# Dense products that nobody reads at the end and inside of a transformer's stages, with late loads, the mask and the value bias moved

## The chip, the cores and the metric

One core of a Trainium2 chip runs the whole program in one launch. The metric is the device time in microseconds (us), taken as the median of the runs shown. TensorE is written PE (PEld is its weight load), VectorE DVE, ScalarE ACT, GpSimd POOL, and SyncE SP; SP issues the transfers here.

## The reference

Four sequences of 512 tokens with 128 features pass twelve stages in float32. Each stage is `x = layernorm(x + stage(x))`, without a learned scale. The stages are: a mamba block of four layers; a cross attention to a context of 77 rows with 16 heads of 8 features and a mask (x0); a mixture of eight experts, two to a token, with a capacity (MoE); then, in each sequence on its own, a local attention, an MLP of the context, a grouped MLP, a lightning attention of 16 heads, a cross attention with biases (x2), a shared MoE, an attention that keeps the 64 highest scores of each row (sparse), a cross attention with biases and an output bias (x3), and a linear layer with the signs of its weights. The parts of the cross attentions that the change touches:

```python
# x0
scores = einsum('bhqd,bhkd->bhqk', q, k) / sqrt(8)
scores = where(mask[:, None, :, :] == 0, -1e9, scores)
attn = softmax(scores)
out = einsum('bhqk,bhkd->bhqd', attn, v) @ W_O
# x2, x3
q, k, v = x @ Wq.T + bq, ctx @ Wk.T + bk, ctx @ Wv.T + bv
out = softmax-attention(q, k, v) @ Wo.T      # x3: + bo
```

The rows of a softmax sum to one, so a bias of v passes through the attention unchanged.

## The kernel before, in words

All tokens stay in SBUF for the whole program as `env.X`, 16 tiles of 128 tokens by 128 features. `program` (L2391) loads them, runs `mamba` over all of it, then a loop of four passes with `enter_batch` (L614) and the masked `cross_attention` (L645), then `moe` (L893) over all 16 tiles, then `load_late` (L1096), and then a second loop of four passes, which this text calls the late loop. Each of its passes takes one sequence through the nine stages that are left. Behind the late loop SP stores all of `env.X` with one transfer (L2459) and waits for it.

Each stage is one block or a few: in a block every engine has a program of its own, engines wait for each other by semaphores, and an `all_engine_barrier` ends the block. No planner sets the order; the order within an engine is the order of the calls in the source.

A stage of the late loop ends in the same way. `normalise` (L543, on DVE) adds the residual, takes the statistics, waits for ScalarE's root and writes the normalised tile of each 128 tokens. `turn_tokens` (L566, on PE) first issues four dense products that nobody reads by way of `keep_busy` (L560), and then waits for each tile and transposes it; `std_and_turn` (L576, on ACT) takes the root and copies the transposed tokens to `XT`, which the next stage reads. `keep_busy` is a product of 128 rows by 256 float32 columns into a bank that is overwritten later.

`cross_attention` works in four chunks of 128 queries. PE computes keys and queries; ScalarE copies both out of their banks, adding the biases in x2 and x3 (the keys go to `kt`); DVE spreads the keys by head (`kb`, a product with the head mask). For each chunk PE multiplies queries and keys in three groups of heads (462, 462 and 308 columns, L698). In x0 DVE then multiplies the scores of a group by the mask as 0 and 1 (L835) and adds a penalty (L836); both mask tensors are made by DVE at the beginning from the integers that SP loads. DVE takes the maximum and subtracts it, ScalarE exponentiates, PE turns the exponentials (L723) and weighs the values with them (L734), DVE divides, PE turns the result (L742), ScalarE copies it (`ot`, L795) and PE projects it (L744). The values are a product of context and weights in ten pieces; in x2 and x3 a product of one row adds the bias to each piece (`one_row` with `rows`, L710), and DVE then spreads the values by head (L859).

`moe` has a first block (gates, choice of experts, counts; SP issues the loads of the gates and of expert 0 and then waits for that expert), then blocks over the experts whose results DVE adds up in `acc`, which a memset has cleared (L974), and a last block in which `finish_layer_norm` (L519) forms X + acc, its statistics, and writes the 16 tiles, all on DVE. `load_late` has two blocks: in the first SP issues 18 loads of weights of the late loop (L1112) and waits for them all; in the second SP issues three more, and DVE casts what they bring to 16 bits (L1133 to L1135).

`grouped_mlp` (L1371) begins with the layer norm of its own input, so PE waits there for DVE. `sparse_attention` (L1634) has a part that projects and finds the kept entries of queries, keys and values, and then goes through the 16 heads in four groups `m` of four: `score` builds score blocks, `contest` compares entries and counts (its result is read by DVE, which makes 0 and 1 of it as `won`), `before` and `seen` sum these into ranks, `value` computes weighted values and `weigh` sums them, each for blocks `jt` of 128 keys. Two halves of a group (2m and 2m+1) follow each other. `sign_linear` (L2280) is the last stage; its `normalise` writes into `env.X`.

The products that nobody reads, as they are issued before:

```python
    keep_busy(t, banks[0], weights, 4)
    for c in range(TB):
        t.wait_ge(sm["xn"], c + 1)
```

Of the kernel before, what the change touches and what calls it, by code (L numbers as in the profile page):

```python
# [637 lines left out]
def leave_batch(nc, env, w, b):  # L638
    with nc.Block() as block:
        @block.vector  # L640
        def _(v):
            v.tensor_copy(env.X[:, bass.ds(b * TB, TB), :], w.X[:, :, :])


def cross_attention(nc, env, w, pre, b, scale, masked, biased, out_bias):  # L645
# [12 lines left out]
    last = pre == "x0"  # L658
    X, XT, ps = w.X, w.XT, w.ps
    with ExitStack() as ctx:  # L660
        sb = lambda n, s, t=F32: ctx.enter_context(nc.sbuf_tensor(pre + n, s, t))
        kt = sb("k_t", [P, SK])
# [14 lines left out]
        s = semaphores(nc, ctx, LN_SEMS + "proj empty cx kt q vb kb sc dd ex pt pte pv on ot ote y mk")  # L677
        psS, psT, psV, psO, psY = ps[0:3], ps[3:5], ps[5], ps[6], ps[7]
        with nc.Block() as block:
# [8 lines left out]
            def _(t):  # L688
                t.matmul(psS[0][:, 0:SK], wt[:, 1, :], w.ctxT[:, :], start=True, stop=True).then_inc(s["proj"], 1)
                t.matmul(psS[1][:, :], wt[:, 0, :], XT[:, :], start=True, stop=True).then_inc(s["proj"], 1)  # L690
                def scores(c):
# [4 lines left out]
                    for g in range(NG):  # L696
                        n = (GH[g + 1] - GH[g]) * SK
                        t.matmul(psS[g][:, 0:n], qt[:, c * P:(c + 1) * P],  # L698
                                 kb[:, GH[g]:GH[g + 1], :].rearrange("p h n -> p (h n)"),
                                 start=True, stop=True).then_inc(s["sc"], 1)  # L700

                def values():

                    t.wait_ge(s["cx"], 1)
                    for x in range(NW):
                        out, at = psT[x // 4][:, (x % 4) * P:(x % 4 + 1) * P], x * P % KP
                        ins = t.matmul(out, cx[:, :, :].rearrange("p a n -> p (a n)")[:, at:at + P], wt[:, 2, :],
                                       start=True, stop=not biased)
                        if biased:
                            ins = t.matmul(out, env.one_row[0:1, :], rows[0:1, 0, :], start=False, stop=True)  # L710
# [27 lines left out]
                def project(c):  # L738
# [6 lines left out]
                    if out_bias:  # L745
                        ins = t.matmul(psY[:, c * P:(c + 1) * P], env.one_row[0:1, :], rows[0:1, 1, :],
# [12 lines left out]
                if not last:  # L759
                    turn_tokens(t, s, X, ps[0:2], env.ident, env.weights["x0"])  # L760

            @block.scalar
            def _(a):
                a.wait_ge(s["empty"], 1)
                a.activation(cx[:, :, 0:SK], w.ctxT[:, None, :].broadcast_to([P, 3, SK]), ACT.Copy).then_inc(s["cx"], 1)
                a.wait_ge(s["proj"], 1)
                if biased:
                    a.activation(kt[:, :], psS[0][:, 0:SK], ACT.Identity, bias=cols[:, 1:2]).then_inc(s["kt"], 1)
                else:
                    a.activation(kt[:, :], psS[0][:, 0:SK], ACT.Copy).then_inc(s["kt"], 1)  # L770
# [20 lines left out]
                def o_out(c):  # L791
# [3 lines left out]
                    a.activation(ot[:, c % 2, :], psO[:, 0:P], ACT.Copy).then_inc(s["ote"], 1)  # L795
# [1732 lines left out]
```

## Time and profile before

| | |
|---|---|
| median of 3 runs | 4128.93 us (4125.3 to 4130.37) |
| the profiled execution's own time | 4126.82 us |
| its span, first to last instruction | 4125.0 us |
| mean granted clock of TensorE | 0.798 |
| busy: PE / PEld / DVE / ACT / POOL | 3297.8 / 1650.3 / 2529.4 / 1505.3 / 992.3 us |
| mamba | 12 to 1171 us |
| four passes of x0 | 1172 to 1406 us, 58.8 each |
| MoE and late loads | 1407 to 1706 us |
| late loop | four passes of 604.2 us from 1706 on |

Within a pass of the late loop: local attention 89 us, context MLP 4.6, grouped MLP 20, lightning 80, x2 41.9, shared MoE 13, sparse 251, x3 45.6, sign 4.2. Busy time is the time in which an engine had an instruction in work; where two stages follow each other through a barrier, an engine's share in the whole span says little about what a stage waits for. PEclk is the clock that TensorE was granted, as a share of its full 2.4 GHz, so 0.50 is 1.2 GHz. In lists by time a row gives the start, the busy time, the engine, the line, the operation, output and inputs, the number of instructions drawn together, and in brackets the idle time of the engine ahead of it with what ended it.

### The profile page before, as it was taken

The page shows a single profiled execution, that of the slowest core. Times are in us where ns is not written, and L with a number is a line of the kernel's source. Part 1 is how long each engine was busy: PE and PEld are TensorE (multiplying, and loading weights), DVE is VectorE, ACT ScalarE, POOL GpSimd, SP SyncE. Part 2 cuts the span into 40 slices and gives each one's busy share as a digit, 9 for nine tenths or more (in the row PEclk, how much of TensorE's full clock was granted, in tenths as well). Part 3 has the DMA queues.
Part 4 walks back from the last instruction along what each step waited for, and adds up shares of the span by engine and source line. Part 5 has one row for each costly group of instructions (what it writes and reads, how often), then busy time and mean ns, then how long its engine had stood idle before and what let it go on. Part 6 is the DMA issues. An engine that isn't in the chain of part 4 may idle for free. (4 is left out here: it accounts for less than half of the span.)

```text
span 4125.0 us, 46540 instructions
## 1 busy us (share of the span) xinstructions
PE 3297.8 (80%) x17236; PEld 1650.3 (40%) x17236; DVE 2529.4 (61%) x3767; ACT 1505.3 (36%) x2293; POOL 992.3 (24%) x585
## 2 busy tenths in 40 slices
PE   5788888888767699579788689798688798688797
PEld 1222222222235476344345345245345255345345
DVE  1888888888967533555655555655544654645654
ACT  3444444444422233131533222443222443223442
POOL 1666666666610000020300030300020300210200
PEclk8888888888866699779668788678788678788677
DMA  1000000000000000300000200000200000200000
GB/s 48 1 0 12 1 1 12 1 1 1 1 4 2 14 18 17 115 1 1 1 1 1 86 1 1 0 1 1 86 1 1 1 1 1 86 1 1 1 1 11
DMA packets 21830, 54.83 MB, mean 13 GB/s; under 512 B 7358, under 2 KB 12961, under 8 KB 19566
## 3 DMA queue, kind: packets, MB, share of 16 engines
q1 hardware_dynamic: 21614, 51.97, 3.4%
q8 instruction: 134, 2.20, 0.2%
q14 instruction: 82, 0.67, 0.1%
HBM read 50.91 MB, written 1.05 MB: 13 GB/s over the span
## 5 line engine op out<-in xcount | busy, mean ns | idle before, releaser
L238 POOL TENSOR_TENSOR mamba_states<-mamba_states,mamba_c_of_state 128x1024 f32<-128x1024 f32 x256 | 601.3, 2353 | 394.9 <-DVE mamba_states L203 394.9
L203 DVE TENSOR_TENSOR_SCAN mamba_states<-mamba_da,bank 128x1024 f32<-128x1024 f32 x256 | 584.8, 2284 | 7.9
L285 ACT ACTIVATE mamba_da<-bank 128x1022 f32<-128x1022 f32 x256 | 261.5, 1022 | 572.8 <-PE bank L392 450.1
L380 PE MATMUL bank<-mamba_dtu,mamba_selectors 32*128 32x512 f32 x1024 | 377.9, 741 | 54.9 <-DVE mamba_states L203 54.9
L165 DVE TENSOR_TENSOR bank<-bank,mamba_b_of_state 128x1024 f32<-128x1024 f32 x256 | 311.7, 1218 | 153.2 <-PE bank L380 152.2
L392 PE MATMUL bank<-mamba_dt,mamba_a_of_state 32*128 32x512 f32 x1024 | 380.7, 736 | 3.7 <-ACT mamba_da L285 3.7
L2225 DVE SCALAR_TENSOR_TENSOR sa_exp<-bank,sa_exp 128x1024 f32<-128x1024 f32 (+3 forms) x128 | 105.2, 822 | 149.9 <-PE bank L1917 149.8
L808 POOL MEMSET x3context_t_three_times<- 128x9 f32 x4 | 0.4, 105 | 817.4 <-POOLq L2277 817.4
L380 PEld LDWEIGHTS bank<-mamba_dtu,mamba_selectors 32*128 32x128 f32 x1024 | 102.8, 209 | 214.1 <-DVE mamba_states L203 116.6
L2217 DVE TENSOR_SCALAR sa_won<-bank 128x1024 f16<-128x1024 f32 x128 | 153.8, 1219 | 48.6 <-PE bank L1858 48.4
L1560 DVE TENSOR_TENSOR lt_decayed<-bank,lt_decay 128x1024 f32<-128x1024 f32 (+3 forms) x128 | 104.9, 824 | 114.4 <-PE bank L1494 114.4
L407 PE MATMUL bank<-mamba_states,mamba_selectors 128*32 128x512 f32 x1024 | 171.2, 750 | 1.9 <-POOL mamba_states L238 1.9
L2044 ACT ACTIVATE sa_won<-bank 128x1024 f16<-128x1024 f32 x128 | 128.2, 1027 | 101.8 <-PE bank L1858 101.1
L2062 ACT ACTIVATE sa_exp<-bank 128x1024 f32<-128x1024 f32 (+3 forms) x128 | 90.1, 704 | 174.9 <-PE bank L1890 132.2
L1296 POOL TENSOR_TENSOR la_products<-la_products 128x512 f32<-128x512 f32 x64 | 81.2, 1269 | 263.1 <-DVE la_products L1333 263.1
L1086 DVE SCALAR_TENSOR_TENSOR moe_acc<-bank,combine_w_pair,moe_acc 128x128 f32<-128x128 f32 x128 | 44.9, 351 | 161.7 <-PE bank L1050 151.8
L429 PE MATMUL bank<-mamba_xn_t,mamba_w_conv 128*128 128x512 f32 x256 | 131.2, 638 | 14.6 <-ACT mamba_before_silu L315 12.8
L1890 PE MATMUL bank<-sa_q_rows,sa_k_rows 32*128 32x256 f32 (+3 forms) x512 | 137.5, 622 | 0.0
L1289 POOL MEMSET la_k_padded<- 128x32 f32 x4 | 0.5, 124 | 556.4 <-POOLq L635 556.4
L1037 PE MATMUL bank<-moe_x_t,moe_w 128*128 128x512 f32 x256 | 121.2, 621 | 16.1 <-PEq L1090 11.3
L1069 ACT ACTIVATE moe_h_t<-bank,moe_b 128x512 f32<-128x512 f32 x128 | 88.0, 687 | 113.3 <-PE bank L1037 112.8
L1050 PEld LDWEIGHTS bank<-moe_w,moe_h_t 128*128 128x128 f32 x1024 | 118.7, 192 | 13.4 <-issue 13.2
(480 smaller groups left out, 6822.8 us busy)
## 6 DMA issues: line engine op xcount, KB each, us to landing
lt_decay<-in_lt_decay SPq DMA_DIRECT2D x4, 4096.0 KB, 16.1
gm_w<-in_gm_w SPq DMA_DIRECT2D x8, 1024.0 KB, 5.8
moe_w<-in_moe_w SPq DMA_DIRECT2D x18, 256.0 KB, 2.7
lt_wq<-in_lt_wq SPq DMA_DIRECT2D x4, 1024.0 KB, 18.4
mamba_w_x_and_taps<-in_mamba_taps SPq DMA_DIRECT2D x4, 640.0 KB, 3.9
lt_rope<-in_lt_rope SPq DMA_DIRECT2D x4, 512.0 KB, 17.0
lt_wo<-in_lt_wo SPq DMA_DIRECT2D x4, 512.0 KB, 20.5
mamba_w<-in_mamba_w SPq DMA_DIRECT2D x4, 404.0 KB, 4.3
```

What stands on the lines that cost most here:

```text
L165: v.tensor_tensor(psU(g), psU(g), Bn[:, task % 2, None, :].broadcast_to([P, 2, S]), ALU.mult)\
L203: v.tensor_tensor_scan(hs[:, g % RH, :, :].rearrange("p f s -> p (f s)"), dA[:, g % RD, :, :].rearrange("p f s -> p (f s)"), psU(g).rearra ...
L238: p.tensor_tensor(h, h, Cn[:, task % 2, None, :].broadcast_to([P, 2, S]), ALU.mult).then_inc(s["m_hc"], 1)
L285: a.activation(dA[:, i % RD, :, 1:S], psA[:, :, 1:S], ACT.Exp).then_inc(s["m_da"], 1)
L380: ins = t.matmul(psU(i)[:, j, :], sU[rows, q, :], dtu[rows, k % 2, f, :], start=True, stop=True)
L392: ins = t.matmul(psA[:, j, :], sA[rows, k // B % 2, f, q, :], dt[rows, k % 2, f, :], start=True, stop=True)
L407: ins = t.matmul(psY[32 * c:32 * c + 32, :], sG[:, q, :], hs[:, (2 * i + c // 2) % RH, c % 2, :], start=False, stop=(q == 3), skip_group_c ...
L429: ins = t.matmul(psP[:, :], wc[:, l % 2, x, f * P:(f + 1) * P], xn[:, x:x + S], start=(x == 0), stop=(x == K - 1))
L1037: t.matmul(ps[k % 4][:, :], w1[:, x, n, :], XT[:, TB * b:TB * b + TB, :].rearrange("p c n -> p (c n)"), start=True, stop=True).then_inc(s[ ...
L1890: ins = t.matmul(ps[6 + hh][:, 0:width[jt]], kf[r, m, jt * P:(jt + 1) * P], qf[r, m % 2, jt * P:S], start=False, stop=True, skip_group_che ...
L2044: a.activation(won[:, 2 * m % 3, :, x, j, :], bank2(base), ACT.Sign).then_inc(s["wa"], 1)
L2217: v.tensor_scalar(won[:, (2 * m + 1) % 3, :, x, j, :], bank2(base + 2), -1.0, 1.0, ALU.max, ALU.min)\
```

## The change

Six things are altered.

1. `turn_tokens` gets a bank `spare` and issues three more products that nobody reads behind the last transposition. Eight of the nine stages of a pass call it.
2. `cross_attention`: DVE reads the keys from their bank, the copy `kt` goes; the value bias is added by ScalarE when it copies the turned result (`ot`), the one-row products of the values go; the mask is a third set of products on PE, `ident16` by `pen` in bfloat16, which adds -1e30 to the hidden scores in the bank, and L835 and L836 go; two `keep_busy` products stand behind the projections.
3. `moe`: the sum `acc` starts as a copy of X; the last block splits the 16 tiles between DVE and ScalarE and holds the three casts. `load_late` becomes a function without a block, whose 21 loads SP issues in the first block of `moe`; `place_late` allocates the tensors ahead of `moe`.
4. `sign_linear`: SP stores the sequence's tokens in each pass, and the end of the program waits for four such stores.
5. `grouped_mlp` begins with five products that nobody reads.
6. `sparse_attention` gets a `keep_busy` of its own with 16-bit operands and 512 columns: twelve products ahead of the first `before`, three ahead of each `seen` block from the third on, one ahead of `value` blocks 1 to 3 of the second half of a group if another group follows, four ahead of the next group's `before`.

```diff
-def turn_tokens(t, sm, X, banks, ident, weights):
+def turn_tokens(t, sm, X, banks, ident, weights, spare):
...
         if c % 2:
             ins.then_inc(sm["tr"], 1)
+    keep_busy(t, spare, weights, 3)
...
+    HIDDEN = -1e30
-        kt = sb("k_t", [P, SK])
-            mf = sb("mask", [P, TB, SK])
-            pen = sb("penalty", [P, TB, SK])
+            pen = sb("penalty", [P, TB, SK], BF16)
+            ident16 = sb("identity16", [P, P], BF16)
...
                 t.matmul(psS[1][:, :], wt[:, 0, :], XT[:, :], start=True, stop=True).then_inc(s["proj"], 1)
+                keep_busy(t, psY, wt, 2)
...
-                        t.matmul(psS[g][:, 0:n], qt[:, c * P:(c + 1) * P],
+                        ins = t.matmul(psS[g][:, 0:n], qt[:, c * P:(c + 1) * P],
                                  kb[:, GH[g]:GH[g + 1], :].rearrange("p h n -> p (h n)"),
-                                 start=True, stop=True).then_inc(s["sc"], 1)
+                                 start=True, stop=not masked)
+                        if masked:
+                            t.wait_ge(s["pen"], 1)
+                            ins = t.matmul(psS[g][:, 0:n], ident16[:, :],
+                                           pen[:, c:c + 1, :].broadcast_to([P, GH[g + 1] - GH[g], SK]), start=False, stop=True)
+                        ins.then_inc(s["sc"], 1)
...
-                                       start=True, stop=not biased)
-                        if biased:
-                            ins = t.matmul(out, env.one_row[0:1, :], rows[0:1, 0, :], start=False, stop=True)
+                                       start=True, stop=True)
...
-                a.wait_ge(s["proj"], 1)
-                if biased:
-                    a.activation(kt[:, :], psS[0][:, 0:SK], ACT.Identity, bias=cols[:, 1:2]).then_inc(s["kt"], 1)
-                else:
-                    a.activation(kt[:, :], psS[0][:, 0:SK], ACT.Copy).then_inc(s["kt"], 1)
...
-                    a.activation(ot[:, c % 2, :], psO[:, 0:P], ACT.Copy).then_inc(s["ote"], 1)
+                    if biased:
+                        a.activation(ot[:, c % 2, :], psO[:, 0:P], ACT.Identity, bias=cols[:, 2:3]).then_inc(s["ote"], 1)
...
-                v.wait_ge(s["kt"], 1)
-                v.tensor_tensor(kb[:, :, :], kt[:, None, :].broadcast_to([P, H, SK]),
-                                env.head_mask[:, :, None].broadcast_to([P, H, SK]), ALU.mult).then_inc(s["kb"], 1)
+                v.wait_ge(s["proj"], 1)
+                keys = psS[0][:, None, 0:SK].broadcast_to([P, H, SK])
+                own = env.head_mask[:, :, None].broadcast_to([P, H, SK])
+                if biased:
+                    v.scalar_tensor_tensor(out=kb[:, :, :], in0=keys, scalar=cols[:, 1:2], in1=own, op0=ALU.add,
+                                           op1=ALU.mult).then_inc(s["kb"], 1)
...
                 if masked:
+                    v.tensor_copy(ident16[:, :], env.ident[:, :])
                     v.wait_ge(s["mk"], 16)
-                    chain(v.tensor_scalar(mf[:, :, :], mi[:, :, :], 0.0, None, ALU.not_equal))
-                    chain(v.tensor_scalar(pen[:, :, :], mf[:, :, :], -1.0, 1e9 / scale, ALU.add, ALU.mult))
+                    v.tensor_scalar(pen[:, :, :], mi[:, :, :], 0.0, HIDDEN, ALU.is_equal, ALU.mult).then_inc(s["pen"], 1)
...
-                        if masked:
-                            m, q = (x[:, c:c + 1, :].broadcast_to([P, a1 - a0, SK]) for x in (mf, pen))
-                            chain(v.tensor_tensor(d, src, m, ALU.mult))
-                            chain(v.tensor_tensor(d, d, q, ALU.add))
-                            src = d
...
                 load_expert(sp, 0, 0, s["e_ahead"])
+                load_late(sp, env, staged)
                 sp.wait_ge(s["e_ahead"], 64)
...
-                v.memset(acc[:, :, :], 0.0)
+                v.tensor_copy(acc[:, :, :], X[:, :, :])
...
-            finish_layer_norm(block, X, acc, XT, st, mv, sd, rs, NT, env, s["e_chain"], s["e_var"], s["e_sd"], s["e_done"])
+            @block.vector
+            def _(v):
+                chain = Chain(v, s["e_chain"])
+                layer_norm_stats(v, chain, acc, st, mv, NT, s["e_var"])
+                v.wait_ge(env.late_loaded, 16 * (len(LATE_WEIGHTS) + len(staged)))
+                v.tensor_copy(env.sa_half[:, :], staged["sa_half"][:, :])
...
+                v.wait_ge(s["e_sd"], 1)
+                chain(v.reciprocal(rs[:, :], sd[:, :]))
+                v.scalar_tensor_tensor(out=shift[:, :], in0=mv[:, :, 0], scalar=-1.0, in1=rs[:, :], op0=ALU.mult,
+                                       op1=ALU.mult).then_inc(s["e_rs"], 1)
+                for t in range(0, NT, 2):
+                    v.tensor_scalar(X[:, t, :], acc[:, t, :], mv[:, t, 0:1], rs[:, t:t + 1], ALU.subtract, ALU.mult)\
+                        .then_inc(s["e_done"], 1)
...
+                for t in range(1, NT, 2):
+                    a.activation(X[:, t, :], acc[:, t, :], ACT.Identity, scale=rs[:, t:t + 1], bias=shift[:, t:t + 1])
...
+def load_late(sp, env, staged):
+
+    for name in LATE_WEIGHTS:
+        at = tuple(slice(None) for _ in env.w[name].shape)
+        sp.dma_start(env.w[name][at], env.d[name]).then_inc(env.late_loaded, 16)
...
             @block.tensor
             def _(t):
+                keep_busy(t, ps[7], env.weights["x0"], 5)
...
                         if m == 0:
+                            keep_busy(0, 12)
...
+                def keep_busy(p, times):
+
+
+                    if p >= 1:
+                        t.wait_ge(s["se"], TB * p)
+                    for _ in range(times):
+                        t.matmul(ps[4][:, :], won[:, p % 3, 0, 0, 0, 0:P], won[:, p % 3, 1, 0, 0, :], start=True, stop=True)
...
+                    if i >= 2:
+                        keep_busy(max(2 * m - 1, 0), 3)
...
+                        if more and jt:
+                            t.wait_ge(s["se"], TB * (2 * m + 1) + jt)
+                            t.matmul(ps[4][:, :], won[:, (2 * m + 1) % 3, 0, 0, 0, 0:P], won[:, (2 * m + 1) % 3, 1, 0, 0, :],
+                                     start=True, stop=True)
...
                     if more:
+                        keep_busy(2 * m + 2, 4)
                         before(m + 1)
...
+            @block.sync
+            def _(sp):
+                sp.wait_ge(s["xn"], TB)
+                dst = env.out[bass.ds(b, 1), :, :].rearrange("o (c p) n -> p (o c) n", p=P)
+                sp.dma_start(dst, env.X[:, bass.ds(b * TB, TB), :]).then_inc(env.output_stored, 16)
...
-                sp.dma_start(out.rearrange("b (c p) n -> p (b c) n", p=P), env.X[:, :, :]).then_inc(output_stored, 16)
-                sp.wait_ge(output_stored, 16)
+                sp.wait_ge(output_stored, 16 * B)
```

## Rows read from the trace of the kernel before

**Rows 1.** The page, the span in 40 slices, granted clock of TensorE.

```profile
PEclk8888888888866699779668788678788678788677
```

**Rows 2.** Stretches at five stages' beginnings: length, busy of five engines, PEclk, DMA share, GB/s.

```profile
2410.20:2416.30 6.10, 6.06 (x20) 5.06 (x20) 3.13 (x14) 1.27 (x5) 0.00 (x0) 0.50 0.00 0
2419.70:2430.00 10.30, 8.35 (x29) 6.26 (x30) 1.71 (x5) 4.34 (x10) 0.00 (x0) 0.50 0.01 2
2444.40:2450.40 6.00, 5.98 (x11) 3.86 (x12) 0.48 (x1) 1.09 (x2) 0.00 (x0) 0.50 0.00 0
2529.60:2535.80 6.20, 5.33 (x8) 2.41 (x9) 2.35 (x3) 1.41 (x3) 0.20 (x3) 0.50 0.00 0
2578.30:2583.60 5.30, 5.30 (x8) 2.20 (x9) 2.16 (x14) 1.42 (x3) 0.00 (x0) 0.50 0.00 0
```

**Rows 3.** Stretches of the sparse stage, same columns: first scores, group halves, summing.

```profile
2679.00:2696.20 17.20, 13.48 (x88) 8.00 (x86) 4.49 (x8) 4.86 (x7) 0.00 (x0) 0.50 0.00 1
2733.90:2748.10 14.20, 12.45 (x145) 7.70 (x142) 7.69 (x10) 7.08 (x12) 0.00 (x0) 0.98 0.01 1
2748.10:2767.80 19.70, 17.30 (x130) 9.02 (x131) 14.83 (x14) 10.67 (x12) 0.00 (x0) 0.67 0.01 2
2767.80:2775.30 7.50, 7.48 (x90) 3.17 (x92) 1.38 (x2) 0.60 (x1) 0.00 (x0) 0.77 0.01 2
```

**Rows 4.** Stretches, same columns: the masked stage x0, the unmasked stage x2.

```profile
1293.00:1343.60 50.60, 40.25 (x170) 28.52 (x170) 38.47 (x74) 14.72 (x25) 0.23 (x3) 0.70 0.02 3
2529.60:2572.10 42.50, 38.77 (x183) 28.18 (x184) 24.08 (x48) 14.72 (x25) 0.20 (x3) 0.78 0.00 1
```

**Rows 5.** By time, all engines: end of MoE, late loads, first row of the late loop.

```profile
1675.94 2.29 DVE L524 TENSOR_TENSOR moe_x_t<-x_tokens,moe_acc 128x2048 f32<-128x2048 f32 x1 [0.99 <-PEq L1090]
...
1683.32 4.19 DVE L529 TENSOR_SCALAR x_tokens<-moe_x_t,moe_mv,moe_rs 128x128 f32<-128x128 f32 x16
...
1704.31 0.58 DVE L1133 CAST sa_half<-sa_half 128x800 f16<-128x800 f32 x1 [16.80 <-DMA sa_half<-in_sa_half]
...
1706.18 0.27 ACT L631 ACTIVATE late_ctx_t<-context_t 128x77 f32 x1 [23.18 <-PEq L1136]
```

**Rows 6.** By time: MoE's first block, SP's last load and rows of VectorE.

```profile
1409.38 0.43 SPq L932 DMA_DIRECT2D moe_b<-in_moe_b  x1
...
1417.22 0.29 DVE L978 TENSOR_REDUCE gate_z<-bank 128x16 f32<-128x128 f32 x1 [8.20 <-PE bank L953]
...
1428.33 0.37 DVE L1013 TENSOR_TENSOR combine_w<-tile_totals 128x128 f32<-128x128 f32 x1
```

**Rows 7.** Groups by line: count, busy, mean ns of one, idle before.

```profile
L835 DVE TENSOR_TENSOR x0scores<-bank,x0mask 128x462 f32<-128x462 f32 (+1 forms) x48 | 27.9, 582 | 13.2 <-PE bank L698 13.2
L836 DVE TENSOR_TENSOR x0scores<-x0scores,x0penalty 128x462 f32<-128x462 f32 (+1 forms) x48 | 28.3, 589 | 1.6
L1243 PE MATMUL bank<-la_weights_t,la_sel 96*128 96x512 bf16 x128 | 45.3, 441 | 8.2 <-ACT la_weights_t L1282 8.2
```

**Rows 8.** By time, VectorE in stage x2: spreading the values.

```profile
2540.64 0.52 DVE L859 TENSOR_TENSOR x2v_of_chunk<-bank,chunk_heads 128x16 f32<-128x16 f32 x5 [2.27 <-PE bank L710]
```

**Rows 9.** By time, end of the lightning stage and beginning of x2.

```profile
2524.26 1.89 PE L563 MATMUL bank<-x_w 128*128 128x256 f32 x8
2527.31 1.09 PE L571 MATMUL bank<-identity,late_tokens 128*128 128x128 f32 x4 [1.16 <-DVE late_tokens L556]
2528.09 0.74 ACT L589 ACTIVATE late_t<-bank 128x256 f32<-128x256 f32 x2
...
2529.60 0.68 PE L689 MATMUL bank<-late_ctx_t,x_w 128*128 128x77 f32 x2 [1.19 <-PEq L1564]
```

**Rows 10.** TensorE's drain at lightning's end: count, three durations in ns, first and last.

```profile
L1470 PEldq DRAIN  x4: 382/383/383, 1923.9 to 3736.4; - x4
```

**Rows 11.** By time, TensorE in the stretch after the sparse stage's first scores.

```profile
2681.05 0.59 PE L1775 MATMUL bank<-sa_half,sa_q_side_tokens 128*128 128x128 f16 x4 [2.01 <-issue]
```

**Rows 12.** The page, DMA issues: count, KB each, us from issue to landing.

```profile
out<-x_tokens SPq DMA_DIRECT2D x1, 1024.0 KB, 5.1
```

More of the change, by code:

```diff
@@ L885, in load_common @@
         if pre != "x0":
-            env.columns[pre] = sb(pre + "_cols", [P, 2])
+            env.columns[pre] = sb(pre + "_cols", [P, 3])
             loads.append((env.columns[pre][:, :], d[pre + "_cols"]))
-            env.rows[pre] = sb(pre + "_rows", [1, 2, P])
-            loads.append((env.rows[pre][:, :, :], d[pre + "_rows"]))
+        if pre == "x3":
+            env.rows[pre] = sb(pre + "_rows", [1, P])
+            loads.append((env.rows[pre][:, :], d[pre + "_rows"]))
     return loads
@@ new lines, in _ @@
+            @block.scalar
+            def _(a):
+                a.activation(sd[:, 0:1], env.eps[:, 0:1], ACT.Sqrt).then_inc(s["e_done"], 1)
+                a.wait_ge(s["e_var"], 1)
+                a.wait_ge(s["e_done"], 1)
+                a.activation(sd[:, :], mv[:, :, 1], ACT.Sqrt, bias=env.eps[:, 0:1]).then_inc(s["e_sd"], 1)
+                a.wait_ge(s["e_rs"], 1)
+                for t in range(1, NT, 2):
+                    a.activation(X[:, t, :], acc[:, t, :], ACT.Identity, scale=rs[:, t:t + 1], bias=shift[:, t:t + 1])
@@ L1093, in moe, with place_late @@
         nc.all_engine_barrier(sems_to_clear=s["numbers"])
-def load_late(nc, env, ctx):
-    d = env.d
+LATE_WEIGHTS = ("la_w", "la_e", "la_wo", "la_mask", "gm_w", "gm_cols", "gm_row", "sm_gate", "sm_w1", "sm_w2",
+                "sa_w", "sa_wo", "sa_desc", "sa_sel", "sa_cols", "sa_ones", "sl_w", "sl_cols")
+def place_late(nc, env, ctx):
     env.w = {}
-    with ExitStack() as inner:
-        s = semaphores(nc, inner, "late_loaded")
-        with nc.Block() as block:
-            @block.sync
-            def _(sp):
-                names = ("la_w", "la_e", "la_wo", "la_mask", "gm_w", "gm_cols", "gm_row",
-                         "sm_gate", "sm_w1", "sm_w2", "sa_w", "sa_wo", "sa_desc", "sa_sel", "sa_cols", "sa_ones",
-                         "sl_w", "sl_cols")
-                for name in names:
-                    shape = list(d[name].shape)
-                    env.w[name] = ctx.enter_context(nc.sbuf_tensor(name, shape, F32))
-                    at = tuple(slice(None) for _ in shape)
-                    sp.dma_start(env.w[name][at], d[name]).then_inc(s["late_loaded"], 16)
-                sp.wait_ge(s["late_loaded"], 16 * len(names))
-        nc.all_engine_barrier(sems_to_clear=s["numbers"])
@@ L1115, in load_late @@
+    for name in LATE_WEIGHTS:
+        env.w[name] = ctx.enter_context(nc.sbuf_tensor(name, list(env.d[name].shape), F32))
     env.sa_counting = ctx.enter_context(nc.sbuf_tensor("sa_counting16", [P, 2, P], BF16))
@@ L1117, in load_late @@
     env.la_sel16 = ctx.enter_context(nc.sbuf_tensor("la_sel16", [6 * H, 2, P], BF16))
[L1118 to L1136 removed]
+    env.late_loaded = ctx.enter_context(nc.semaphore("late_loaded"))
+def load_late(sp, env, staged):
+    for name in LATE_WEIGHTS:
+        at = tuple(slice(None) for _ in env.w[name].shape)
+        sp.dma_start(env.w[name][at], env.d[name]).then_inc(env.late_loaded, 16)
+    for name, dst in staged.items():
+        at = tuple(slice(None) for _ in dst.shape)
+        sp.dma_start(dst[at], env.d[name]).then_inc(env.late_loaded, 16)
 def load_experts(sp, env, b, sem):
@@ L1524, in _ @@
                 out(NQ - 1)
[L1525 removed]
+                turn_tokens(t, s, X, ps[0:2], env.ident, env.weights["x0"], ps[7])
             @block.scalar
@@ L2405, in program @@
         inputs_loaded, output_stored = (ctx.enter_context(nc.semaphore(n)) for n in ("inputs_loaded", "output_stored"))
+        env.out, env.output_stored = out, output_stored
         with nc.Block() as block:
```

65 lines of the change are left out of this document (24 added, 41 removed).

## The prediction

> **What bounds the kernel now.** I read the page first, for the clock and the engines, then the stretches of the second of the four passes of the late loop (they are alike), then single rows. The page's clock line has TensorE at full clock in the first quarter alone and between 0.6 and 0.9 afterwards [rows 1]; of the two levels that is a mixture of 2.4 and 1.2 GHz. In the late loop TensorE works more than half of most stages, and five short stages begin at 1.2 GHz with TensorE busy nearly all the time [rows 2]: 6.06 + 8.35 + 5.98 + 5.33 + 5.30 = 31.0 us a pass. In the long sparse stage the same holds for the stretch after the first scores, for the second half of each group of heads, and for the summing and weighing after it, while the first half of a group runs at 0.98 [rows 3]. In the masked early stage it is VectorE that leads: 38.47 us busy of 50.60, against 24.08 of 42.50 in the stage of the same shape without a mask [rows 4]. Between MoE and the late loop nothing but loads and a layer norm runs for 30 us [rows 5].
>
> **The change part by part** (a minus is time saved; us of the whole kernel).
>
> *End of MoE and late loads.* Now it takes from 1675.94 to 1706.18 [rows 5], 30.2. The sum with the tokens (2.29) goes, the second block of loads and its casts move forward, and the sixteen 0.26 us tiles (4.19) are split over two engines. What is left: statistics, root and reciprocal from 1678.23 to 1683.32 = 5.1, 0.6 by which the three casts (the widest 0.58) outlast the root, 0.3 for the new shift, eight tiles on ScalarE at some 0.41 = 3.3, one barrier and the entry 1.3: 10.6, so **-19.6**; bounds -17 and -21, by how fast ScalarE's tiles follow each other. The 21 loads move to SP in MoE's first block, behind expert 0's and in front of SP's wait for that expert: at some 0.47 us from one issue to the next (the issue of expert 0's last lasts 0.43) they end near 1409.8 + 10 = 1420, while VectorE keeps that block open to 1428.7 [rows 6]; expert 1's load comes after it. They cost nothing. If they landed late they would delay expert 1, which has half a pair's time to spare. The copy of X into the sum in place of the memset stands in front of a wait of 8.2 for the gates' products [rows 6], which hides it.
>
> *Masked stage.* Two VectorE operations a score group go, 27.9 + 28.3 = 56.2 over four batches [rows 7], 14.0 a batch. In their place TensorE gets one 16-bit product a group: nearest is the 16-bit row of 512 columns, 45.3 us for 128, 0.35 each, so 0.35 x 1232/512 = 0.85 a chunk, 3.4 a batch. TensorE then leads, as in the unmasked stage, which takes 42.5 including 2.1 for a bias that this one lacks: 42.5 - 2.1 + 3.4 = 43.8 against 50.6, 6.8 a batch, **-27**. Bounds: -44 (all of VectorE's time less the products) and -10 (TensorE at half clock). I stay at the unmasked row, since it is the same code. The wait for the mask stands in front of the first of these products alone; behind it on TensorE stand the scores and values, for which VectorE and ScalarE wait. VectorE's one mask operation replaces two, after the keys.
>
> *Value bias.* Ten one-row passes a stage leave TensorE's queue. VectorE waits 2.27 for the last of them [rows 8], so I take 2.1 a stage and eight stages, -17, and -1 for the key copy on ScalarE (the query's path ends later); **-18**, bounds -8 and -34 (half and twice).
>
> *Three products behind the turning products.* Four products take 1.89 [rows 9], so three take 1.3 at full clock. The turning ends at 2528.40, ScalarE's copies at 2528.83, and the next stage begins 0.77 later. TensorE's drain at the end of a block lasts 0.38 [rows 10], to the end of the last turning product: the barrier waits for TensorE's work. The products end at 2529.7, so the barrier moves by 0.87; at half clock they take 2.6, and it moves by 2.2. Eight stages, four passes, one stage in eight at half clock: (7 x 0.87 + 2.2) x 4 = **+33**; bounds +28 and +70. All engines wait for it.
>
> *What the clock gives back in the short stages.* If they begin at 2.4 GHz, half of the 31.0 goes at most. On the path: 1.2 of the context MLP (the rest of its 6.06 are products that nobody reads), 1.8 of the grouped one (ScalarE's activations lead then), 3.0 in lightning, 2.2 in the cross attention (VectorE's scores follow), 2.6 in the shared MoE: 10.8. I take four fifths: 8.6 x 4 = **-35**; bounds 0 and -62.
>
> *The sparse stage.* At full clock the second half of a group has 17.30 x 0.67 = 11.6 of TensorE's work, and VectorE's 14.83 leads [rows 3]; I take 16.5 for 19.7, and three products between 0.35 each against it: 2.15. Summing and weighing: 7.48 x 0.77 = 5.8, 1.7 saved. Three such groups. The stretch from 2679.0 has 13.48 of TensorE's work at half clock, 6.7 saved at most, less 2.2 for the twelve products (4.2 in an idle of 2.0 [rows 11]) and 1.3 for ScalarE's exponentials: 3.2. Together 3 x 3.85 + 3.2 = 14.8. Here much of the work uses 32 or fewer rows of the array, and rows at 2.4 GHz fall back in it, so I take two thirds: 9.6 x 4 = **-38**; bounds +28 and -59. The three products in front of the later seen blocks I cost at nothing: TensorE waits there for VectorE's comparisons; without that cover they cost 1.1 a block.
>
> *Smaller ones.* The products at the beginning of the cross attentions lie beside ScalarE's and VectorE's work on keys and queries; in the masked stage they stick out by some 0.75 (two take 0.95): +3. Those of the grouped MLP fit into its layer norm at full clock; +1. **+4**, bounds 0 and +17. The output per pass: the last store is a quarter as large and issued a barrier sooner; 5.1 [rows 12] becomes some 2.5, -3, and SP's issue of 0.43 [rows 6] delays the last barrier of the passes, +1: **-2**, bounds -3.5 and +1.
>
> **Sum:** -19.6 - 27 - 18 + 33 - 35 - 38 + 4 - 2 = -102.6. The profiled execution took 4126.8, 2.1 below the median of 4128.9; 4126.8 - 102.6 = 4024.2, so I give **4026**.
>
> **The rivals.** *A. The clock only pays for the products.* Within a group full clock is lost in spite of a busy TensorE [rows 3], so the returns may stop at half: -36 of -73, which just pays for the +37 of products. What is left is the rebuild, -67: 4062. The Trainium skill (TensorE: Matmul & The Clock Gate, Part 1) says that the ramp's penalty is under 1% of a typical span and not worth modelling. By that rule the clock could return 41 of the 73, and the time would be 4058, beside this rival. The trace speaks against it as far as the loss here is no single ramp: half clock comes back in stage after stage [rows 2, 3].
>
> *B. The clock holds nearly everywhere.* For it: the first half of a group holds it [rows 3], and so may the masked stage with dense products. Full returns, -62 - 59, products at +28, the masked stage -44: -178, 3951.
>
> *C. Slower.* The products end before a barrier through which TensorE is idle anyway; if that idle time alone takes the clock away, each product is only a delay, at half clock: +70 behind the turning, 4 x 7 = +28 in the sparse stage, +17 at the beginnings, 115 against the rebuild's 67: 4177. It decides from the point where the products cost more than 67, some 1.9 a barrier with the others. Against it: the four products in front of the turning are mostly at full clock already.
>
> *D. The masked stage doesn't gain.* TensorE there at half clock with more to do: -10 in place of -27, 4043. Its clock is 0.70 [rows 4].
>
> **How the numbers follow.** Forecast 0.48, A 0.25, B 0.15, C 0.05, D 0.07. The range 3965 to 4085 leaves out the lower two thirds of B, C and the upper end of A (some 0.2). 0.2% is 8 us, about what a measurement can tell from no change: faster 0.94 (all but C and an A that runs out), same 0.01, slower 0.05.
>
> **What would show it.** Right: MoE's last row to the late entry near 11; the masked stage's two VectorE lines gone and the stage near 44; no one-row products beside the values; drains of TensorE of over 1 us at each stage's end, and the barrier 0.9 later behind ScalarE's copies; the first rows of lightning, cross attention and shared MoE at a granted clock of 1.0; the second half of a group near 17. Wrong: those starts still at 0.5; a group's second half still near 19.7; VectorE waiting for the masked scores; a wait on the late loads.

## The result and the profile after

The changed kernel takes 4006.89 us (median of 4 runs, 4001.53 to 4009.91) against 4129.47 before: a ratio of 0.9704, 95% interval 0.9687 to 0.972. The forecast was 4026 with a range of 3965 to 4085. Own time of the two profiled executions: 4126.82 and 4006.54, so 120.3 us went where the sum had 102.6.

The first lines of the page of the changed kernel:

```profile
PE 3260.3 (81%) x17712; PEld 1608.9 (40%) x17712; DVE 2465.2 (62%) x3663; ACT 1505.4 (38%) x2290; POOL 992.4 (25%) x585
...
PEclk7788888898877799899698798698799698798698
```

There are 476 TensorE products more, and TensorE is busy 37 us less: its mean granted clock went from 0.798 to 0.845. Of the late loop's slices (the last 24) ten are at 9, where [rows 1] has one; but a 6 is still in every pass.

The five beginnings of [rows 2] in the second pass of the late loop, same columns and order (context MLP, grouped MLP, lightning, x2, shared MoE):

```profile
2331.90:2338.00 6.10, 3.94 (x18) 2.54 (x18) 2.69 (x11) 2.47 (x5) 0.00 (x0) 1.00 0.00 1
2342.90:2353.20 10.30, 8.59 (x60) 6.87 (x59) 2.04 (x6) 6.56 (x19) 0.00 (x0) 1.00 0.00 0
2365.80:2371.80 6.00, 6.00 (x18) 3.48 (x19) 2.66 (x4) 1.09 (x2) 1.27 (x1) 1.00 0.01 3
2449.00:2455.20 6.20, 5.48 (x24) 3.45 (x24) 4.49 (x7) 1.05 (x2) 0.08 (x2) 1.00 0.00 0
2496.50:2501.80 5.30, 5.28 (x23) 3.18 (x23) 2.16 (x14) 2.72 (x6) 0.00 (x0) 1.00 0.00 2
```

All five now have 1.00 where they had 0.50. In 6 us of lightning TensorE gets through 18 products in place of 11.

Stretches of the changed kernel, same columns: the first two answer to [rows 4] (x0, x2), the last three to rows of [rows 3] (a group's second half, the summing, and the stretch that begins where the first scores end):

```profile
1274.40:1314.60 40.20, 35.72 (x186) 26.80 (x186) 24.38 (x50) 14.14 (x24) 0.15 (x3) 0.84 0.02 4
1859.70:1899.00 39.30, 34.86 (x178) 26.73 (x179) 24.48 (x51) 14.71 (x24) 0.18 (x3) 0.83 0.00 0
...
2071.10:2088.80 17.70, 16.09 (x140) 7.30 (x140) 14.67 (x14) 10.64 (x12) 0.00 (x0) 0.94 0.01 1
2088.80:2095.20 6.40, 6.40 (x91) 2.57 (x90) 1.38 (x2) 0.60 (x1) 0.00 (x0) 0.89 0.01 3
2008.70:2022.40 13.70, 12.09 (x104) 6.60 (x102) 5.00 (x9) 4.92 (x7) 0.00 (x0) 0.89 0.00 1
```

The masked stretch went from 50.6 to 40.2, with VectorE's 38.47 busy down to 24.38 and the clock up from 0.70 to 0.84. The second half of a group went from 19.7 to 17.7, the stretch behind the first scores from 17.2 to 13.7.

By time, the end of MoE and the first row of the late loop, and, in MoE's first block, the last of the 21 late loads and VectorE's last row:

```profile
1633.13 3.19 DVE L58 BATCH_NORM_STATS2 moe_bn<-moe_acc 128x6 f32<-128x128 f32 x16 [0.98 <-PEq L1091]
...
1637.44 0.54 DVE L1098 CAST sa_half<-sa_half 128x800 f16<-128x800 f32 x1
...
1638.79 3.18 ACT L1117 ACTIVATE x_tokens<-moe_acc,moe_shift,moe_rs 128x128 f32<-128x128 f32 x8 [0.93 <-DVE moe_shift L1103]
1642.95 0.27 ACT L632 ACTIVATE late_ctx_t<-context_t 128x77 f32 x1 [0.97 <-PEq L1118]
```

```profile
1380.24 0.43 SPq L1143 DMA_DIRECT2D sa_half<-in_sa_half  x1
...
1384.79 0.37 DVE L1014 TENSOR_TENSOR combine_w<-tile_totals 128x128 f32<-128x128 f32 x1
```

From the first row to the late entry it is 9.8 us, where [rows 5] had 30.2; nothing waits for a late load, and the last load is issued 4.5 us before VectorE's last row in the block.

By time, the end of lightning in the first pass, and TensorE's drain there:

```profile
1857.28 0.74 ACT L590 ACTIVATE late_t<-bank 128x256 f32<-128x256 f32 x2
1857.44 1.46 PE L563 MATMUL bank<-x_w 128*128 128x256 f32 x6
...
1859.67 0.42 PE L683 MATMUL bank<-late_ctx_t,x_w 128*128 128x77 f32 x2 [0.77 <-PEq L1572]
```

```profile
L1478 PEldq DRAIN  x4: 1633/1634/1635, 1857.3 to 3632.3; - x4
```

The drain is 1.63 long and not 0.38 [rows 10], and the next stage begins 1.65 after ScalarE's copies (1858.02), where it was 0.77 [rows 9]: each barrier comes 0.88 later.

Time by stage, all passes summed, each from a stage's first instruction to the next stage's first (worked out from the traces, so that a stage's normalisation and turning are in it, which the times of the stages in the section on the time before leave out; the runs in the last four columns follow below):

| stage | before | after | rebuild only | no trailing | no begin | tail and shift |
|---|---|---|---|---|---|---|
| x0 | 221.2 | 180.2 | 185.8 | 182.9 | 184.0 | 176.9 |
| MoE, late loads | 299.5 | 276.6 | 276.8 | 276.4 | 278.8 | 278.9 |
| entries of the late loop | 13.3 | 20.3 | 20.9 | 20.4 | 20.6 | 12.3 |
| local attention, context MLP | 422.4 | 423.5 | 423.4 | 422.1 | 424.2 | 428.3 |
| grouped MLP | 101.7 | 95.7 | 101.6 | 87.9 | 107.5 | 95.5 |
| lightning | 341.1 | 332.8 | 341.0 | 341.1 | 340.4 | 338.9 |
| x2 | 187.8 | 181.4 | 174.7 | 178.5 | 169.8 | 163.7 |
| shared MoE | 72.6 | 63.9 | 72.4 | 59.7 | 68.2 | 62.7 |
| sparse | 1026.0 | 1003.1 | 1035.4 | 1005.5 | 1002.6 | 1008.2 |
| x3 | 204.6 | 194.9 | 180.8 | 193.6 | 186.6 | 187.8 |

The rest: mamba is the same code throughout and differs by up to 7 us between executions (1158.8 to 1165.8), as much as several of the differences between totals below; the end of the program is 3.5 shorter; the sign stage is within 4.

### The profile page after: what moved, and what is told of

The parts are those of the page before. It is cut to its first block and busy times, and to the rows that moved or that the text cites. A ratio compares the mean times of both kernels' runs of the same rounds, so it can differ in the third digit from the quotient of the medians.

```text
span 4004.7 us, 47347 instructions
## 1 busy us (share of the span) xinstructions
PE 3260.3 (81%) x17712; PEld 1608.9 (40%) x17712; DVE 2465.2 (62%) x3663; ACT 1505.4 (38%) x2290; POOL 992.4 (25%) x585
## 5 line engine op out<-in xcount | busy, mean ns | idle before, releaser
L563 PE MATMUL bank<-x_w 128*128 128x256 f32 x536 | 151.9, 429 | 3.0 <-PEq L1375 3.0
L1070 ACT ACTIVATE moe_h_t<-bank,moe_b 128x512 f32<-128x512 f32 x128 | 87.9, 687 | 114.0 <-PE bank L1038 113.5
L563 PEld LDWEIGHTS bank<-x_w 128*128 128x128 f32 x536 | 113.4, 223 | 28.3 <-issue 13.3
## 6 DMA issues: line engine op xcount, KB each, us to landing
lt_rope<-in_lt_rope SPq DMA_DIRECT2D x4, 512.0 KB, 17.7
lt_wo<-in_lt_wo SPq DMA_DIRECT2D x4, 512.0 KB, 20.4
```

The costliest lines, as they stand in the source:

```text
L563: t.matmul(bank[:, 0:2 * P], weights[:, 0, :], weights[:, 2:4, :].rearrange("p a n -> p (a n)"), start=True, stop=True)
```

## The experiments

The kernel before, run beside each group of them, had medians of 4124.4 to 4129.6. So medians of different groups compare to some 5 us; the stage times say where a difference lies.

**No trailing products.**

```diff
-    keep_busy(t, spare, weights, 3)
```

> The changed kernel without the three products behind the turning products. Theory (they carry full clock over the barrier): each of 32 barriers comes 0.88 us earlier, -28, and the next stages begin at 1.2 GHz again, lightning +3.0, shared MoE +2.9, the two cross attentions +2.0 each, context and grouped MLP +1.8 together, times four: +47. Sum +19 against the changed kernel's 4007: 4026, and a granted clock of 0.50 in the first 6 us of lightning. Rival (the beginnings keep their clock for other reasons, the products are only a delay): -28, 3979, and 1.0 in lightning's first 6 us.

Measured 4000.52 us (ratio to before 0.9696, 0.968 to 0.9713): not slower than the changed kernel; by the medians it is 6 faster, by the ratios 3. Lightning, x2 and shared MoE at their beginnings, second pass:

```profile
2364.10:2370.10 6.00, 5.99 (x11) 3.85 (x12) 0.49 (x1) 1.08 (x2) 0.00 (x0) 0.50 0.00 0
2449.40:2455.60 6.20, 6.20 (x12) 3.55 (x13) 2.03 (x2) 1.09 (x2) 0.12 (x2) 0.51 0.01 3
2494.00:2499.30 5.30, 5.26 (x23) 3.18 (x23) 2.16 (x14) 2.68 (x6) 0.00 (x0) 1.00 0.00 2
```

Each theory holds in some stages. Lightning begins at half clock again and takes 2.1 more. The shared MoE begins at full clock without the products and is 0.8 shorter. The grouped MLP is 2.0 a pass shorter without them, more than its own delay. x2 begins at half clock, and yet takes 44.6 in every pass against 44.7 in three passes of the changed kernel: there the full clock at the beginning is followed by a drop 19 us in (1878.6 to 1882.0 at 0.50 in the first pass), which is missing here. The 32 delays of 0.88 cost 28; the returns are at most of the same size, and the products as a whole bring nothing.

**No products inside the sparse stage.**

```diff
-                            keep_busy(0, 12)
...
-                        keep_busy(max(2 * m - 1, 0), 3)
...
-                        keep_busy(2 * m + 2, 4)
```

> The changed kernel without the products inside the sparse stage. Theory (they hold the clock in the second halves of the groups): the stage goes from 250.6 back to 257.4 us (256.5 of before and 0.9 of trailing products), +27 over four passes: 4034. Rival (they only fill waits, and the stage is shorter because it begins with full clock): the stage stays within 1 us of 250.6, 4007 within 4.

Measured 4028.8 (0.977, 0.9747 to 0.9792): 22 slower. The products do shorten the stage, by more than the theory's 6.8 a pass, with one more thing. The sparse stage of the first pass, in this kernel and then in the changed one, same columns:

```profile
1923.60:2184.80 261.20, 211.53 (x1617) 104.20 (x1617) 146.20 (x192) 107.67 (x160) 39.07 (x31) 0.71 0.00 1
```

```profile
1920.10:2170.70 250.60, 211.43 (x1674) 97.17 (x1675) 146.37 (x192) 107.77 (x160) 39.09 (x32) 0.80 0.00 1
```

With 57 products less it takes 10.6 us more, at a clock of 0.71 and not 0.80. Over four passes the sparse stage is 38.4 longer (1041.5 against 1003.1), but the x3 behind it, whose code is the same in both, takes 44.8 a pass where it took 48.7, 15.7 less, at a clock of 0.85 and not 0.75. What the products bring in one stage is in part lost again in the next.

**The mask on VectorE, the 16-bit products kept beside it.**

```diff
+                            chain(v.tensor_tensor(d, src, m, ALU.mult))
+                            chain(v.tensor_tensor(d, d, q, ALU.add))
...
+                            t.matmul(psO[:, P:P + 308], ident16[:, :],
+                                     pen[:, c:c + 1, :].broadcast_to([P, 4, SK]), start=True, stop=True)
```

> The changed kernel with the mask on VectorE again (two operations a score group), while TensorE's 16-bit products stay, into columns that nobody reads. Theory (VectorE led the masked stage): the stage goes from 44.3 to about 54 us, +39 over four batches: 4046. Rival (the stage is shorter because TensorE has denser work and a higher clock): it stays within 2 us of 44.3, at most 4015.

Measured 4041.66 (0.979, 0.9772 to 0.9808); the stage takes 54.8 to 56.2. The theory holds: x0 is 41 longer over four batches, all of what it had won. TensorE has as many products as in the changed kernel (those that nobody reads have 308 columns each) and waits for VectorE (38.86 busy), 4.6 us at the longest, at a clock of 0.73:

```profile
1240.60:1291.70 51.10, 41.93 (x186) 29.12 (x186) 38.86 (x77) 14.41 (x24) 0.08 (x2) 0.73 0.01 3
```

**The rebuild alone**: these lines and those of the sparse stage above taken out.

```diff
-    keep_busy(t, spare, weights, 3)
...
-                keep_busy(t, psY, wt, 2)
...
-                keep_busy(t, ps[7], env.weights["x0"], 5)
```

> The changed kernel without any of the new dense products: what is left is the rebuild (mask, value bias, late loads, output). Theory (the products bring some 40 us net): 4127 - 23 for MoE's end and the late loads - 4 at the end of the program + 7 in the entries of the late loop - 18 for the value bias - 37 for the mask = 4052. Rival (the clock returns only what the products cost): 4007 within 6.

Measured 4044.23 (0.9803, 0.9787 to 0.982). The theory holds: the rebuild brings 80, the products 37 more (41 by the ratios). Of x0's 41 the rebuild alone has 35. x2 and x3 are shorter here (174.7 and 180.8) than with the products (181.4 and 194.9), and 37 shorter than before; the sparse stage, where the rebuild changes nothing, is 9 longer than before.

**One-row products behind the values again.** They add ones here and not the bias, so this kernel's output is another; what counts is the time.

```diff
+                        if biased:
+                            ins = t.matmul(out, env.one_row[0:1, :], env.one_row[0:1, 0:P], start=False, stop=True)
```

> The changed kernel with one-row products behind the value pieces of x2 and x3 again (they add ones, so the output is shifted by that; the value bias is still added later). Theory (VectorE waits for the last of them, 2.1 us a stage): x2 and x3 take 2.1 us longer each, +17: 4024. Rivals: half of that, hidden beside the first scores (+8, 4015); all ten passes on the path (+34, 4041).

Measured 4035.45 (0.9774, 0.9757 to 0.979): 28.6, above the theory's 17 and nearer the upper rival; 23.5 of it lie in x2 and x3. By time, x2 of the first pass in this kernel: the first and last of the one-row rows, the scores of the second chunk, and VectorE's wait:

```profile
1869.92 0.48 PE L710 MATMUL bank<-one_row 1*128 1x128 f32 x2
...
1873.25 0.48 PE L710 MATMUL bank<-one_row 1*128 1x128 f32 x2
...
1873.66 4.03 PE L693 MATMUL bank<-x2k_by_head,x2q_t 128*128 128x462 f32 x6
...
1873.77 0.94 DVE L857 TENSOR_TENSOR x2v_of_chunk<-bank,chunk_heads 128x16 f32<-128x16 f32 x10 [1.83 <-PE bank L710]
```

And the same scores in the changed kernel:

```profile
1866.49 2.31 PE L693 MATMUL bank<-x2k_by_head,x2q_t 128*128 128x462 f32 x6 [1.21 <-DVE x2scores L835]
```

They begin 8.39 us behind the stage's first product (1865.27) and not 6.82 (1859.67), and then take 4.03 and not 2.31: the wait is 1.6. The other 1.7 is the clock, which falls to 1.2 GHz at 1874.0, just behind the one-row products. These don't always take it along: in the kernel before, the same scores behind one-row products of the same shape ran at 1.00:

```profile
2540.54 2.34 PE L698 MATMUL bank<-x2k_by_head,x2q_t 128*128 128x462 f32 x6
```

**One store at the end again, and VectorE's code shifted.**

```diff
-                sp.dma_start(dst, env.X[:, bass.ds(b * TB, TB), :]).then_inc(env.output_stored, 16)
...
+                sp.dma_start(out.rearrange("b (c p) n -> p (b c) n", p=P), env.X[:, :, :]).then_inc(output_stored, 16)
```

> The changed kernel with one store of all tokens at the end of the program again. In the changed kernel the entries of the late loop's passes 2 to 4 take 5.6 us and not 3.4. Theory (a block of VectorE's code ends just behind the first instruction of the loop, and the next is fetched only then): the entries stay near 5.6, and the end of the program is 3.5 longer: 4010. Rival (the store's transfer delays VectorE's code): the entries go back to 3.4, -7 and +3.5: 4003.

```diff
+                for i in range(8):
+                    v.memset(shift[:, i:i + 1], 0.0)
```

> The changed kernel with eight one-column memsets more on VectorE in the program's first block, ahead of all loops, beside the first loads. Theory (position of the code): the loop's head moves out of the old block of code, and the entries of passes 2 to 4 take 3.4 us again in place of 5.6: -7, 4000. Rival (the store's transfer, or a wait that the store brings): they stay at 5.6, 4007.

Measured 4005.54 (0.9699, 0.9683 to 0.9715) and 3999.33 (0.9689, 0.9673 to 0.9705). VectorE's first instruction in the second pass, in the changed kernel, with the store at the end, and with the code shifted:

```profile
2234.30 0.43 DVE L621 COPY late_tokens<-x_tokens 128x512 f32 x1 [7.46 <-issue]
```

```profile
2238.24 0.43 DVE L621 COPY late_tokens<-x_tokens 128x512 f32 x1 [6.81 <-issue]
```

```profile
2232.77 0.43 DVE L621 COPY late_tokens<-x_tokens 128x512 f32 x1 [5.28 <-issue]
```

The entries take 5.5 to 6.0 with the store moved away, and 3.1 with eight instructions more ahead of the loop: the position of the code, not the store. In the trace VectorE's sequencer stands 2.4 us between two register instructions at the loop's head, from 2231.80 to 2234.18, without waiting for a semaphore, and a queue that carries instructions (the trace doesn't say whose) moves two blocks at 2232.07 and 2232.41; before the change the next block came at 2310.44, when the copy had begun. The 8 us of the entries went; lightning lost 6 of its gain and x2 won 10, so that the clock's steps had moved too.

**A dense tail in the cross attentions.**

```diff
+                    else:
+                        keep_busy(t, psO[:, 2 * P:4 * P], wt, 3)
                     turn_and_weigh(c)
```

> The changed kernel with three dense products more in each of the twelve cross attentions, in front of the turning of the last chunk, where scores of a next chunk stand for the other chunks. Theory (the last chunk falls to 1.2 GHz because no dense work is in it; at 2.4 GHz its weighing takes 2.3 and not 4.3, its turning 1.5 and not 2.2, the rest 0.5 less): -3 a stage, -36 in all, 3971. Rival (the clock falls there in any case): the products wait in the path, +0.7 a stage, 4015.

Measured 3994.57 (0.968, 0.9664 to 0.9696): 12 faster than the changed kernel, a third of the theory. The weighing of the last chunk of x2, first pass, in the changed kernel and here:

```profile
1890.44 4.29 PE L732 MATMUL bank<-x2v_of_chunk,x2p_t 128*128 128x16 f32 x20
```

```profile
1888.76 1.46 PE L563 MATMUL bank<-x_w 128*128 128x256 f32 x6
...
1891.62 2.30 PE L732 MATMUL bank<-x2v_of_chunk,x2p_t 128*128 128x16 f32 x20
```

In x2 it does what the theory says, 44.7 to 41.3 in three passes of four. In x0 the first batch goes from 47.4 to 41.3, the other three from 44.3 to 44.5. In these, too, the tail brings the end of the stage to full clock (below, the third batch of the changed kernel and the second one here), but the first 6.1 us are at 0.50 where they were at 0.71, and the clock falls once more 16.4 us into the batch, so that nothing is left:

```profile
1304.70:1314.60 9.90, 8.35 (x36) 7.12 (x36) 2.67 (x4) 3.57 (x8) 0.00 (x0) 0.52 0.00 0
```

```profile
1256.00:1266.00 10.00, 7.35 (x52) 6.09 (x51) 4.00 (x10) 4.92 (x9) 0.00 (x0) 0.96 0.00 0
```

In x3 (48.7 to 49.1) the clock had fallen before the tail was reached, and it fell again behind it.

**No products at the beginnings.**

```diff
-                keep_busy(t, psY, wt, 2)
...
-                keep_busy(t, ps[7], env.weights["x0"], 5)
```

> The changed kernel without the two products behind the projections of the cross attentions and without the five at the beginning of the grouped MLP. Theory (the grouped MLP ran its layer norm's transpositions at 1.2 GHz for want of dense work): the grouped MLP takes 25.4 + 0.9 us in place of 24.3, and a part of x0's gain of 2 us a batch goes, together +8 to +16: 4015 to 4023. Rival (as the forecast had it, they cost 4 and return nothing): 4003.

Measured 4019.48 (0.9742, 0.9726 to 0.9759), 12.6 slower. The grouped MLP's beginning, where the changed kernel has 1.00 in the second row of its list:

```profile
2348.70:2359.00 10.30, 7.63 (x29) 5.55 (x30) 2.04 (x6) 4.38 (x11) 0.00 (x0) 0.67 0.01 2
```

The theory holds: the grouped MLP takes 107.5 in place of 95.7, x0 184.0 in place of 180.2. By the table lightning is 7.6 longer too, and x2 and x3 are 20 shorter: the total is the sum of many such shifts.

**Combinations.** First the tail, the shifted code, and trailing products behind three stages alone; then six products more at the end of x0; then the tail and the shifted code with all trailing products.

```diff
-    keep_busy(t, spare, weights, 3)
+    keep_busy(t, spare, weights, times)
```

> The changed kernel with trailing products only behind the grouped MLP, lightning and the shared MoE, with VectorE's code shifted and with the dense tail of the cross attentions. Theory (the three effects add): -12 of the tail, -7.5 of the code, and -8 (five of eight trailing groups gone, at 0.88 a pass each, less what they returned): 3979. Rival (the clock's gains depend on each other, so that stages change places): -10 in all, 3997.

```diff
+                if last:
+                    keep_busy(t, ps[0], wt, 6)
```

> The kernel before this in the list, with six dense products more at the end of each batch of x0, while VectorE normalises and TensorE stands idle. Theory (the next batch's first 6 us run at 1.2 GHz because TensorE was idle 5 us ahead of them): -2 a batch, -8: 3971. Rival (the entry's own idle time takes the clock away again): no change, 3979, or the products outlast the normalisation, +1 a batch.

> The changed kernel with the dense tail of the cross attentions and with VectorE's code shifted, all trailing products kept. Theory (the entries' 8 us don't hang on the clock, and the tail's 12 are kept): 3987, with entries of 3.1 us and x2 near 41. Rival (the shift moves the clock's steps against the stages, and part of the tail's gain goes, as in the combined kernel, which gained 15 where the sum of its parts was 28): 3995.

Measured 3992.2 (0.9665, 0.9648 to 0.9681), 4001.87 (0.9702, 0.9684 to 0.972) and 3986.94 (0.9658, 0.9643 to 0.9673). The first fell short of its sum, as its rival said. The second is 10 slower than the first, where 8 less was expected; x0 takes 179.5 against 176.9, and what else costs the 10 is not shown, since the two profiled executions (4000.1 and 3996.51) don't have the difference. The third holds its theory and is the fastest kernel here, 143 us under the one before; its two gains add up. In the first kernel x3 took 48.0, 52.4, 52.3 and 45.5 in its four passes. This is the whole stage in the second and in the fourth pass:

```profile
2753.90:2806.20 52.30, 47.47 (x200) 34.22 (x200) 26.63 (x61) 15.82 (x28) 0.15 (x3) 0.72 0.00 1
3941.60:3987.10 45.50, 40.43 (x200) 29.52 (x200) 26.53 (x61) 15.78 (x28) 0.23 (x3) 0.86 0.00 1
```

It is the same code in one execution: 200 products each time, at a mean clock of 0.72 and of 0.86.

## Why the prediction was right, and where it was not

The direction, the size and the split hold: the rebuild was put at -67 and brought 80, the products with what the clock returns at -36 and brought 37. Inside of these two sums several steps were off, and that they cancelled is luck: by stage, x0 and the grouped MLP won more than forecast, the sparse stage less, and the entries of the late loop lost 7 that had no step.

- **End of MoE and late loads, -19.6.** The stretch from the last barrier of the experts to the entry shrank by 20.4; the whole of MoE by 22.8, since its first block became shorter too: VectorE waits 6.13 for the gates' products, where [rows 6] had 8.20. The working holds: the casts stand beside the root, ScalarE's eight tiles take 3.18, and no load is late.
- **Masked stage, -27 and +3.** x0 fell by 41, near the bound of -44 (whose working, 56.2 less four times 3.4, gives 42.6). That VectorE led is shown by the run with the mask back. The step that was mis-sized is "I stay at the unmasked row": that row had a clock of 0.78 in it, and the stretch took 40.2 and not 43.8. In the changed kernel the unmasked x2 takes 39.3 where the sum had 40.4. From the first product to VectorE's sum with the tokens the masked stage takes 39.56 and x2 38.11, at nearly the same clock (0.84 and 0.83): 1.45 more, where 3.4 were added for the mask's products. These take 4.3 a batch and not 3.4, since the 0.35 was the busy time of products that overlap (441 ns each [rows 7]); two thirds of it are hidden:

```profile
L698 PE MATMUL bank<-x0penalty,x0identity 128*128 128x462 bf16 (+1 forms) x48 | 17.1, 357 | 0.0
```

- **Value bias, -18.** Undone it costs 28.6. The wait of VectorE was the right place, 1.83 in that run; the rest there is clock, which the term left out. How much of it the change itself won is not separated: in the run of the rebuild alone x2 and x3 are 37 shorter than before, in the changed kernel 16.
- **Trailing products +33, returns in the short stages -35.** The delay is right to a hundredth (0.88 against 0.87). The returns are right in lightning alone (3.0 a pass ahead of the delay). They assumed that each stage's beginning hangs on the products right ahead of it; the shared MoE's does not, and x2's is paid back at its end. For these products rival A was the better story.
- **Sparse stage, -38.** Against before, which the term was about, the stage is 22.9 shorter, or 26.4 without the 3.5 of trailing products that were priced by themselves: the term was 12 too large. That the stage is 38.4 shorter than in the run without its products is a coincidence of numbers, since that run's stage is longer than before; and 22 of it reached the total, since x3 gives 15.7 back. "The three products in front of the later seen blocks I cost at nothing" failed in the first group: from its first seen block to the first scores it is 6.4 where it was 4.4 (and 4.4 in the run without them). With 2.4 more that the stage had lost before it came there, the first scores end 88.6 us into the stage and not 84.2, and this is made up only some 103 us into it.
- **Smaller ones, +4.** The five products of the grouped MLP were taken for an expense of 1; taken out again they cost 11.8, since its stretch of [rows 2] was at 1.2 GHz; against before the stage is 6.0 shorter.
- **Output, -2.** The end is 3.5 shorter where 3 were priced. The 7 us in the entries had no step: the change moved VectorE's code, and eight instructions more ahead of the loop take them away.

Rival B did not come: many stretches still fall to half clock. C did not either: each barrier costs 0.88, which is the price at full clock, and not the 2.2 that C took. D is excluded by the 41 that x0 won.

The Trainium skill (TensorE: Matmul & The Clock Gate, Part 1) puts the ramp's penalty under 1% of a typical span, and says this of the clock's rise at a kernel's start. No run here shows what that first rise costs. The products of this change brought 37 of 4044 us, 0.9%, and with the tail some 49 (57 less 8 of the code), 1.2%, both net of what the products cost. The trailing ones alone cost 28, so by these numbers the clock gave back at least 65, 1.6%, where rival A had 41 from that figure: half clock comes back in every pass, and this is the return of many rises.

What stays open: what sets the moments at which the clock falls inside x3 was not separated; the runs show only that they move when stages ahead of it are changed.

## What to carry to other kernels

A dense product that nobody reads is worth its time where it stands in a wait of TensorE and the work behind it is limited by TensorE, as ahead of the grouped MLP's transpositions or in the last chunk of x2; ahead of a barrier it delays all engines, so it has to be checked stage by stage. The gains of such products need not add: a stage that gets faster moves the clock's steps in the next ones, so that three parts worth 28 brought 15, while two worth 20 brought 20; a sum over stages is only worth what a run of the combination shows. Work taken off the engine that leads, or out of its way (the mask, the thin bias products, the loads behind a barrier), was the larger part.

## What was not expected

One stage of the same code took 45.5 to 52.4 us in one execution (x3, in the first combination), with its clock between 0.86 and 0.72. Five one-row products (ten passes) among the values made these take 4.1 us (1869.61 to 1873.7) instead of 1.28; the scores behind them took 4.03 instead of 2.31 there, and 2.34 in the kernel before. And eight instructions of VectorE ahead of all loops, worth nothing in themselves, made three loop entries 2.4 us shorter each.
